# Experts' matmuls on TensorE: inputs and outputs in groups of two, then four

**Profiler page.** The page is one execution under the profiler, slowest core; times in us unless marked ns, Lnnn a source line. Parts: engine busy times, 40 slices in busy tenths (PEclk is TensorE's granted clock), DMA queues, the critical chain, the costliest instruction groups (busy, mean ns, idle before and its releaser), DMA issues.

```text
span 275.3 us, 2686 instructions; the slowest of 8 cores (267.9 to 275.3 us)
## 1 busy us (share of the span) xinstructions
PE 205.9 (75%) x810; PEld 72.9 (26%) x810; DVE 200.1 (73%) x222; ACT 145.5 (53%) x224; POOL 156.1 (57%) x99
## 2 busy tenths in 40 slices
PE   0799989898366978388847585496446899999991
PEld 0534353134112522115201141022101233333430
DVE  0444597798396799999988979999999438445542
ACT  1374763156853496964973479536720266433430
POOL 0007515503340368977399755995635919778881
PEclk9999997999957899687965999689855899999998
DMA  6999300000059635898029981799202633455500
GB/s 116 298 302 308 125 0 0 1 0 4 0 145 229 179 83 158 202 233 184 0 79 193 230 205 39 161 211 249 48 0 78 242 130 97 153 185 186 179 5 20
DMA packets 12146, 36.18 MB, mean 131 GB/s; under 512 B 1348, under 2 KB 3684, under 8 KB 11876
## 3 DMA queue, kind: packets, MB, share of 16 engines
q1 hardware_dynamic: 12132, 36.01, 49.3%
HBM read 33.06 MB, written 1.38 MB: 125 GB/s over the span
## 4 chain that ended last, share of the span: by engine, by line
PE 29%; DVE 20%; DMA 13%; issue 8%; ACT 8%; POOL 5%; POOLq 1%; SPq 0%; DVEq 0%; ACTq 0%
DMA arena<-dt_rows 11%; PE psum L935 11%; DVE arena L1319 6%; PE psum L943 5%; PE psum L639 4%; DVE psum L1311 3%; ACT arena L1140 2%; PE psum L832 2%; DVE arena L471 2%; POOL arena L1256 2%; DMA dt_rows<-arena 2%; DVE arena L479 2%; PE psum L890 1%; POOL arena L1037 1%; PE psum L585 1%
## 5 line engine op out<-in xcount | busy, mean ns | idle before, releaser
L1256 POOL TENSOR_TENSOR arena<-arena 128x1024 f32<-128x1024 f32 (+1 forms) x36 | 75.6, 2114 | 36.7 <-DVE arena L1319 35.0
L1319 DVE TENSOR_TENSOR_SCAN arena<-arena,psum 128x1024 f32<-128x1024 f32 (+1 forms) x36 | 73.3, 2045 | 3.6 <-DVE psum L1311 1.2
L1140 ACT ACTIVATE arena<-arena,neg_a 128x510 f32<-128x510 f32 x64 | 41.8, 709 | 22.9 <-DMA arena<-dt_rows 21.6
L1270 POOL TENSOR_TENSOR arena<-arena 128x512 f32<-128x512 f32 x32 | 40.1, 1270 | 12.8 <-ACT arena L1169 12.8
L1311 DVE TENSOR_TENSOR psum<-psum,arena 128x1024 f32<-128x1024 f32 x32 | 38.8, 1211 | 3.2 <-PE psum L857 2.5
L1408 DVE TENSOR_TENSOR arena<-psum,arena 128x512 f32<-128x512 f32 x32 | 21.9, 690 | 22.1 <-POOL arena L1270 21.8
L1169 ACT ACTIVATE arena<-psum 128x512 f32<-128x512 f32 x32 | 19.0, 597 | 30.9 <-PE psum L935 30.8
L935 PE MATMUL psum<-arena,w_raw 64*128 64x512 f32 x128 | 35.0, 649 | 0.0
L890 PE MATMUL psum<-arena,pack 128*32 128x512 f32 x128 | 25.6, 751 | 9.1 <-POOL arena L1256 9.1
L861 PE MATMUL psum<-arena,rsel 96*128 96x512 bf16 x48 | 16.5, 429 | 17.6 <-DVE arena L1319 17.6
L857 PE MATMUL psum<-arena,psel 128*128 128x512 bf16 x48 | 16.7, 506 | 8.9 <-POOL arena L1052 3.7
(11 more groups left out here) (166 smaller groups left out, 284.5 us busy)
## 6 DMA issues: line engine op xcount, KB each, us to landing
arena<-dt_rows SPq DMA_DIRECT2D x32, 512.0 KB, 7.3
arena<-d_rows SPq DMA_DIRECT2D x14, 512.0 KB, 4.5
arena<-in_xin SPq DMA_DIRECT2D x8, 512.0 KB, 12.2
arena<-arena SPq DMA_DIRECT2D x12, 128.0 KB, 6.5
pack<-in_params SPq DMA_DIRECT2D x1, 1178.0 KB, 17.9
w_raw<-in_wmoe SPq DMA_DIRECT2D x1, 1024.0 KB, 19.2
dt_rows<-arena SPq DMA_DIRECT2D x4, 256.0 KB, 2.1
arena<-d_rows SPq DMA_DIRECT2D x4, 256.0 KB, 3.5
```

What stands on the lines that cost most here:

```text
L1140: act.activation(by_seq(wide(t.decay, n, 1))[:, :, 1:T], by_seq(wide(t.landing, n, 1))[:, :, 1:T], ACT.Exp, scale=core.neg_a[:, at:at + 1] ...
L1256: pool.tensor_tensor(part, part, t.cm[r % 2].unsqueeze(1).to_broadcast([128, w, WIDE]), ALU.mult).then_inc(S("ch"), w)
L1270: pool.tensor_tensor(part, part, wide(t.landing, n, 1), ALU.mult).then_inc(S("act_d"), 1)
L1319: dve.tensor_tensor_scan(wide(t.state, n, w), wide(t.decay, n, w), wide(t.dx_bank, n, w), 0.0, ALU.mult, ALU.add)\
```

**Old kernel.**

| what | us |
|---|---|
| time, median of 3 runs (lowest to highest) | 275.69 (275.53 to 275.95) |
| span of the profiled execution, slowest core (all cores) | 275.3 (267.9 to 275.3) |
| TensorE busy | 205.9 (75%) |
| VectorE busy | 200.1 (73%) |
| GpSimd busy | 156.1 (57%) |
| ScalarE busy | 145.5 (53%) |
| experts' inputs on TensorE (L935) | 35.0 |
| experts' outputs on TensorE (L943) | 18.9 |

**Reference program.**

```python
logits = jnp.einsum('bsd,de->bse', x, gate_w) + gate_b
probs = jax.nn.softmax(logits, axis=-1)
top_probs, top_idx = jax.lax.top_k(probs, 2)
...
h1 = jnp.einsum('bsd,edh->bseh', x, w1)
h2 = jnp.einsum('bsd,edh->bseh', x, w2)
hidden = jax.nn.silu(h1) * h2
expert_out = jnp.einsum('bseh,eho->bseo', hidden, w3)
return jnp.einsum('bseo,bse->bso', expert_out, dispatch)
```

**Patch.** The order of TensorE's instructions in the experts' stage. In the first half, inputs go out as before, but from expert 5 on outputs are given two at a time, after every odd expert. In the second half they go four inputs, four outputs. No other engine's program is changed.

```diff
         for e in range(EXPERTS):
             expert_in(0, e)
+            if e % 2 and e >= LAG:
+                if e > LAG:
+                    expert_out(e - 1 - LAG)
+                expert_out(e - LAG)
             if e == PE_LAST["states"]:
                 sum_states(3, 3, 0, 1)
                 sum_states(3, 3, 2, 2)
             if e == PE_LAST["states"] + 1:
                 sum_states(3, 3, 3, 3)
-            if e >= LAG:
-                expert_out(e - LAG)
             if e == PE_LAST["out"]:
                 project_out(3)
...
-        for e in range(0, EXPERTS, 2):
-            expert_in(1, e)
-            expert_in(1, e + 1)
-            expert_out(EXPERTS + e - LAG)
-            expert_out(EXPERTS + e + 1 - LAG)
+        for e in range(0, EXPERTS, 4):
+            for k in range(4):
+                expert_in(1, e + k)
+            for k in range(4):
+                expert_out(EXPERTS + e + k - LAG)
         for n in range(2 * EXPERTS - LAG, 2 * EXPERTS):
             expert_out(n)
```

**Outcome.** Change in run time: -0.89%.

The kernel with the change takes 273.39 us (median), the kernel before 275.64 us beside it; the ratio is 0.9911, with a 95% interval of 0.9889 to 0.9934. That is 2.45 us less by the ratio (275.64 x 0.0089), with 1.8 to 3.1 us as its interval. The medians are of all 15 runs of each kernel, while the ratio leaves out the runs in a slower state that some executions of any kernel show, so it is not quite the medians' quotient.

A forecast was written before the change was run, and what follows sets the result against it. TensorE was taken to set the pace in the experts' stage. Gains of 1.65 us in the first half, 1.05 us in the second and 0.43 us in the tail sum to 3.1 us, so 272.6 us, range 271.7 to 274.2.

The forecast's parts named there:

- The main cause: Experts' stage: TensorE sets the pace; each switch from inputs to outputs and back costs about 0.35 us, only switches are removed.
- First half: Experts 4 to 15: six pairs could give 2.1 us, less 0.45 us for a wait, leaving about 1.65 us.
- The wait it named: First half: expert 9's input waits for a bank freed by expert 5's gated product, held by the routing; 0.45 us off.
- Second half up to input 28: Four inputs and four outputs take 5.51 us against 5.86 us, 3 x 0.35 = 1.05 us gained up to input 28.
- Tail: After input 28: the last product ends 7.67 us after it and not 8.10 us, 0.43 us earlier.
- The way to slower: Experts' stage: ring and order hold TensorE 0.7 us in each of ten groups, time about 279.5 us; chance of slower 0.04.

**Why the time fell by less than the prediction's sum.**

The main cause is the one predicted: TensorE sets the pace of most of the experts' stage, and going from an expert's inputs to outputs and back costs it 0.35 us that no other work hides. An input by itself takes 1.06 us and each further one in a row 0.86 us; an output takes 0.58 us, and each further one 0.43 us. With the second half put to one input, one output, there are six more switches from expert 16 to 28, and that stretch took 19.70 us in place of 17.59 us, 2.11 us more; with the outputs merely later and as many switches, the pace stayed at 2.93 us for two experts. The change takes out ten such switches, six in the first half and four in the second; the stage ends 2.54 us earlier on every core, and the time fell by 2.45 us (1.8 to 3.1 us).

What makes a switch cost 0.35 us was not separated. Inputs multiply on 64 rows by 128 columns and outputs on 128 rows by 64 columns. The Trainium skill, in "TensorEngine Tiling (Array Packing)", section "Key Properties", says that a change of the tiling mode, not only of the tile, drains TensorE. The trace agrees in so far as the cost comes back at every change between the two shapes, 0.20 us more for a first input and 0.15 us more for a first output. But a part of it also comes without such a change. An input's four records start two by two; in a first input the second two start 0.53 us after the first two, in a further one 0.43 us, and in the third of four inputs, with no change of shape ahead of it but with weights that come late (below), 0.52 us. So about 0.10 of the 0.35 us may be weights that come late, an estimate from these records; for the rest no run here tells a drain from a weight load that is not hidden.

The prediction's sum was 3.1 us. Its terms came out so (experts 0 to 15 are the first half, 16 to 31 the second):

- First half: 2.1 us for six pairs of experts less 0.45 us for one wait were forecast, so 1.65 us; measured 1.28 us. The wait it named is there: the input of expert 9 waits for the gated product of expert 5, which the routing holds, and that cost 0.47 us: from input 8 to input 10 it took 3.91 us before, 0.35 us less was due, and it took 4.03 us. What it missed is the first pair, experts 4 and 5: the input of expert 6 needs the bank that expert 4's silu frees, and that silu stands behind two table loads of 1.28 us each. Counted from the last scan's output projection the input starts at 7.94 us as before, so the first pair's 0.35 us is all lost. With the table loads left out that input came 0.42 us earlier, but only 0.18 us of it were left at the input of expert 10, as the wait at expert 9 grew. Both losses have one root: the three pairs of experts 4 to 9 can give little more than the product of expert 5 comes forward. In the kernel before, the chain of waits leaves TensorE there and runs from the routing's logits (L909) through VectorE to that product:

```profile
226.80 0.58 PE psum L909 x4
...
231.26 0.70 DVE arena L1408
231.96 0.04 issue
232.01 0.65 PE psum L943 x4
```

From the same place that product starts at 11.84 us before, 11.67 us with the change and 11.49 us without the table loads, and the input of expert 10 at 15.13, 14.90 and 14.72 us. The logits start 0.35 us earlier with the change (6.96 us and not 7.31 us), for the one switch saved ahead of them. Without the table loads the product comes 0.35 us earlier too; the table loads take 0.18 us of that. So the first three pairs gave 0.23 us, where 1.05 us less 0.45 us was forecast, and the last three pairs gave the 1.05 us forecast.

- Second half up to input 28: 1.05 us forecast, 0.78 us measured. Four inputs took 3.72 us and not 3.64 us, and the term mis-sized is the third input: h1, the part of an input that the silu reads, has two banks, so the third and the fourth input wait for the silu of the expert two back. The timelines of ScalarE and of TensorE's weight loads, with the whole change, show it:

```profile
242.85 0.60 ACT L1171 ACTIVATE arena<-psum 128x512 f32<-128x512 f32 x1 [1.48 <-PE psum L935]
```

```profile
242.22 0.19 PEld L935 LDWEIGHTS psum<-arena,w_raw 64*128 64x128 f32 x2 [0.23 <-issue]
242.65 0.19 PEld L935 LDWEIGHTS psum<-arena,w_raw 64*128 64x128 f32 x2 [0.23 <-issue]
243.50 0.30 PEld L935 LDWEIGHTS psum<-arena,w_raw 64*128 64x128 f32 x4 [0.65 <-ACT arena L1171]
```

The silu ends at 243.45 us, and the third input's weights follow at 243.50 us; at the pace of the second input's, 0.43 us apart, they would have come at 243.08 us. Most of that delay is hidden: TensorE loses 0.09 us, as the third input's second two records start 0.52 us after its first two and not 0.43 us. The fourth input's weights wait for a silu too, and TensorE loses nothing there. Three groups make 0.27 us. No run changed the number of banks, so this cause is read from the trace and not tried.

- Tail, from the input of expert 28 to the last output: 0.43 us forecast, 0.48 us measured; GpSimd did the last four weightings by the dispatch in 4.95 us, not 5.0 us.
- The way to slower, hidden tiles that come free too late, did not come: in the groups of four TensorE waited for no hidden product until the tail, each product followed its weighting within 0.15 us, and GpSimd was idle for 0.64 us between two groups.

Together: with 0.37 us and 0.27 us less in the halves and 0.05 us more in the tail, 3.13 us become 2.54 us.

The Trainium skill, in "ScalarE activation tables: per-element evaluation and per-set limits", section "What a function is on this engine", puts two functions of different sets one table load of 1283 ns apart. The trace agrees: each of the two table loads ahead of expert 4's silu took 1.28 us.

**What to carry to other kernels.**

Where TensorE sets the pace and alternates between two shapes of matmul, count the changes of shape and price one by the rows, as two single ones less a run of two; here the 0.35 us held in either half. Count only the switches on a stretch where that engine holds the chain of waits: where the routing held it, three pairs of experts gave 0.23 us and not 3 x 0.35 us. Before grouping further, follow for each input that moves forward the bank it writes and who frees it: a group longer than the ring (here two banks of h1) gives part of the gain back, and table loads or routing on another engine can swallow a whole group's. Two waits in a row on one engine do not add up: taking the first away, by leaving out the table loads, gave 0.18 of 0.42 us.

**What the runs showed that was not expected.**

The experts' stage takes the same time on all eight cores within 0.03 us, while its start differs by 7.4 us. The same group of records in the kernel before, on core 0 and on core 1:

```profile
212.01 0.65 PE L902 MATMUL psum<-arena,pack 128*64 128x256 f32 x4 [0.79 <-DVE arena L1327]
```

```profile
219.42 0.65 PE L902 MATMUL psum<-arena,pack 128*64 128x256 f32 x4 [0.78 <-DVE arena L1327]
```

So the kernel's time, that of the slowest core, carries the scatter of all that comes ahead. With the second half's order alone, a gain of 1.25 us that the stage shows on every core gave a ratio of 0.9994 in one timing and 0.9931 in another.

TensorE's clock comes into the stage low. Three stretches of the kernel before, busy time by engine (TensorE's first) and then the granted clock (1.00 is the 2.4 GHz level, 0.50 the 1.2 GHz level):

```profile
205.00:212.00 7.00, 4.54 (x20) 0.46 (x12) 6.67 (x5) 0.37 (x1) 3.63 (x3) 0.50 0.07 27
212.30:215.50 3.20, 3.20 (x12) 1.18 (x8) 2.66 (x3) 0.60 (x1) 3.17 (x3) 0.57 0.45 170
233.00:244.00 11.00, 11.00 (x56) 3.29 (x54) 5.18 (x9) 4.04 (x8) 8.31 (x7) 1.00 0.49 156
```

The first two inputs, right after a stretch in which TensorE was busy for 4.54 of 7.00 us, took 3.32 us at a mean of 0.57; a pair at 1.00 takes 1.99 us.
